# A split first load and three moved weight pieces in a graph attention, graph convolution and LSTM kernel

## The edit

The fourth group of x (16 tiles) is loaded in two transfers of eight tiles, each with a semaphore of its own, and the statistics of its first half are taken before phase A's first tick instead of in tick 1. The transposed adjacency is loaded on the sync engine's queue behind that group, and no longer on ScalarE's queue. Three pieces of the LSTM weights' split are made in GpSimd's turns 2, 3 and 5, where all pieces were made from turn 7 on, the last three behind the last turn.

```diff
+        x_half_in = sem("x_half_in")
...
         def _(sp):
-            for (lo, cnt), arrived in zip(X_GROUPS, x_in):
+            def load(lo, cnt, arrived):
                 sp.dma_start(xs[:, lo:lo + cnt, :].rearrange("p (b u) f -> p b (u f)", u=2),
                              x_v[:, lo // 2:(lo + cnt) // 2, :]).then_inc(arrived, 16)
+
+            for c, (lo, cnt) in enumerate(X_GROUPS):
+                if c == FIRST:
+                    load(lo, cnt // 2, x_half_in)
+                    load(lo + cnt // 2, cnt // 2, x_in[c])
+                    sp.dma_start(adjT_raw[:, :, :], adj_t.rearrange("(p u) n -> p u n", u=2)).then_inc(adjT_in, 16)
+                else:
+                    load(lo, cnt, x_in[c])
...
             pieces = [(p, m, c) for p in range(2, SKIPS + 1) for m in range(2) for c in range(2)]
+            PIECE_TURNS = [2, 3, 5] + list(range(7, PAIRS))
             for q in range(PAIRS):
                 second_norm(q)
                 if q in (4, 6):
                     second_scale(q // 2)
-                if q >= 7:
-                    split_weights(*pieces[q - 7])
-            for piece in pieces[PAIRS - 7:]:
-                split_weights(*piece)
+                if q in PIECE_TURNS:
+                    split_weights(*pieces[PIECE_TURNS.index(q)])
             nc.gpsimd.nop().then_inc(wl_ok, 1)
...
-            act.dma_start(adjT_raw[:, :, :], adj_t.rearrange("(p u) n -> p u n", u=2)).then_inc(adjT_in, 16)
...
             def first_statistics(c, part=0):
 
-                dve.wait_ge(x_in[c], 16)
+                dve.wait_ge(x_half_in if (c, part) == (FIRST, 0) else x_in[c], 16)
...
             nc.vector.tensor_scalar(even_odd(adj_neg), of_pairs(adj_raw), 0.0, MASKED, ALU.is_equal, ALU.mult
                                     ).then_inc(adj_neg_ok, 1)
+            first_statistics(FIRST)
...
-                    for part in range(2):
+                    for part in range(1 if t == 1 else 0, 2):
                         first_statistics(FIRST + t - 1, part)
```

## The computation

```python
def reference(x, adj, L0_gnn_W, L0_gnn_a, L1_gnn_Wg0, ...):
    h = jnp.maximum(_layernorm(x, axis=-1), 0.0)
    x = x + _L0_gnn_ref(h, adj, L0_gnn_W, L0_gnn_a)
    h = jnp.maximum(_layernorm(x, axis=-1), 0.0)
    x = x + _L1_gnn_ref(h, adj, L1_gnn_Wg0, L1_gnn_bg0, L1_gnn_Wg1, L1_gnn_bg1,
                        L1_gnn_Wih, L1_gnn_Whh, L1_gnn_bih, L1_gnn_bhh)
    return x

# _L0_gnn_ref
    Wh = jnp.einsum('bnf,fo->bno', h, W)
    e = (Wh @ a1)[:, :, None] + (Wh @ a2)[:, None, :]
    e = jnp.where(e >= 0, e, ALPHA * e)
    e = jnp.where(adj_matrix[None] == 0, -jnp.inf, e)
    return jnp.einsum('bij,bjo->bio', jax.nn.softmax(e, axis=-1), Wh)

# _L1_gnn_ref
    h = jax.nn.relu(jnp.einsum('ts,bsh->bth', adj, x @ Wg0 + bg0))
    h = jax.nn.relu(jnp.einsum('ts,bsh->bth', adj, h @ Wg1 + bg1))
    for p in range(1, MAX_SKIP + 1):
        nw = Tv // p
        wins = h[:, :nw * p, :].reshape(Bv * nw, p, Hd)
        last = _lstm_last(Wih[p - 1], Whh[p - 1], bih[p - 1], bhh[p - 1], wins)
        h = h.at[:, jnp.arange(nw) * p + (p - 1), :].set(last.reshape(Bv, nw, Hd))
```

## The kernel as it stood

| what | value |
|---|---|
| median of 3 runs | 436.74 us (436.7 to 436.98) |
| the profiled execution | 436.52 us |
| its span in the profile | 434.7 us |
| mean granted TensorE clock | 0.993 |
| TensorE matmul busy | 414.9 us (95%) |
| VectorE busy | 381.7 us (88%) |
| ScalarE busy | 299.4 us (69%) |
| GpSimd busy | 109.5 us (25%) |
| from 10 to 20 us: TensorE, VectorE busy | 6.81 us, 8.65 us |
| from 180 to 200 us: TensorE, VectorE, GpSimd busy | 19.31 us, 19.48 us, 10.12 us |

### One profiled run, no edit

The page is one execution under the profiler, slowest core; times in us unless marked ns, Lnnn a source line. Parts: engine busy times, 40 slices in busy tenths (PEclk is TensorE's granted clock), DMA queues, the critical chain, the costliest instruction groups (busy, mean ns, idle before and its releaser), DMA issues.

```text
span 434.7 us, 7764 instructions
## 1 busy us (share of the span) xinstructions
PE 414.9 (95%) x2471; PEld 366.4 (84%) x2471; DVE 381.7 (88%) x996; ACT 299.4 (69%) x572; POOL 109.5 (25%) x208
## 2 busy tenths in 40 slices
PE   7689999979899999999999999999999999999995
PEld 6477888869899999987788888999999988887884
DVE  5999999997799999999878878978878789889996
ACT  4779999964576766746767776776767765574453
POOL 3578341423679677660000000000000000000000
PEclk9989999999999999999999999999999999999998
DMA  8900000000000000000000000000000000003215
GB/s 262 379 21 2 2 3 0 0 2 0 2 0 2 1 0 0 0 0 2 1 0 2 0 2 0 0 3 2 0 2 0 2 0 1 2 24 100 70 50 146
DMA packets 14437, 11.74 MB, mean 27 GB/s; under 512 B 963, under 2 KB 13894, under 8 KB 14150
## 3 DMA queue, kind: packets, MB, share of 16 engines
q1 hardware_dynamic: 13142, 10.44, 7.5%
q10 hardware_dynamic: 1264, 0.92, 0.7%
HBM read 7.16 MB, written 4.19 MB: 26 GB/s over the span
## 4 chain that ended last, share of the span: by engine, by line
PE 54%; DVE 27%; issue 8%; ACT 4%; POOL 3%; DVEq 2%; DMA 1%; ACTq 0%; POOLq 0%
PE ps L1138 31%; PE ps L1292 12%; PE ps L1296 6%; DVE score L814 5%; DVE score L780 4%; DVE xs L828 3%; DVE stats L729 2%; DVE work L850 2%; DVE stats L770 2%; DVE y L894 1%; ACT s_hi L653 1%; PE ps L1118 1%; POOL v_norm L536 1%; ACT work L689 1%; DMA a<-in_a_gat 1%
## 5 line engine op out<-in xcount | busy, mean ns | idle before, releaser
L689 ACT ACTIVATE work<-ps,bl 128x512 f32<-128x512 f32 (+2 forms) x204 | 111.0, 627 | 25.6 <-PE ps L1296 18.3
L1138 PE MATMUL ps<-h_hi,wl_hi 128*128 128x512 f32 (+3 forms) x252 | 93.6, 371 | 2.1 <-DVE h_lo L877 1.4
L1138 PE MATMUL ps<-h_hi,wl_lo 128*128 128x512 f32 (+3 forms) x252 | 92.8, 368 | 0.0
L1138 PE MATMUL ps<-h_lo,wl_hi 128*128 128x512 f32 (+3 forms) x252 | 92.7, 368 | 0.0
L679 ACT ACTIVATE work<-work 128x512 f32<-128x512 f32 (+2 forms) x56 | 31.5, 570 | 46.2 <-DVE work L992 35.4
L1138 PEld LDWEIGHTS ps<-h_hi,wl_hi 128*128 128x128 f32 x252 | 47.5, 188 | 10.1 <-DVE h_lo L877 2.7
L536 POOL TENSOR_SCALAR v_norm<-xs,scale,shift 128x128 f32<-128x128 f32 x64 | 43.1, 686 | 42.7 <-DVE s_lo L915 36.4
L1138 PEld LDWEIGHTS ps<-h_lo,wl_hi 128*128 128x128 f32 x252 | 47.4, 188 | 6.6
L1138 PEld LDWEIGHTS ps<-h_hi,wl_lo 128*128 128x128 f32 x252 | 47.5, 188 | 5.6
L1292 PE MATMUL ps<-s_hi,wl_hi 128*128 128x512 f32 (+2 forms) x144 | 51.6, 361 | 0.0
L1292 PE MATMUL ps<-s_hi,wl_lo 128*128 128x512 f32 (+2 forms) x144 | 51.2, 358 | 0.0
(11 more groups left out here) (144 smaller groups left out, 936.6 us busy)
## 6 DMA issues: line engine op xcount, KB each, us to landing
result<-xs SPq DMA_DIRECT2D x14, 256.0 KB, 2.3
xs<-in_x SPq DMA_DIRECT2D x3, 1024.0 KB, 12.4
work<-in_w_ih_t SPq DMA_DIRECT2D x1, 1024.0 KB, 12.1
work<-in_w_hh_t SPq DMA_DIRECT2D x1, 1024.0 KB, 11.0
xs<-in_x SPq DMA_DIRECT2D x2, 256.0 KB, 3.4
xs<-in_x SPq DMA_DIRECT2D x1, 512.0 KB, 6.0
adj_raw<-in_adj ACTq DMA_DIRECT2D x1, 256.0 KB, 7.3
adjT_raw<-in_adj_t ACTq DMA_DIRECT2D x1, 256.0 KB, 7.8
```

Of the source, the lines that this page charges most:

```text
L689: nc.scalar.activation(lw[:, par, g, 0:cols], ps[:, 4 * par + g, 0:cols], ACT.Tanh if g == G else ACT.Sigmoid, bias=bl[:, (p - 1) * GATES ...
L1138: ins = nc.tensor.matmul(dst, a, b, start=start and n_ == 0, stop=stop and n_ == 2)
```

## Timing with the edit

New time over old: 0.9963, so close to no change.

The changed kernel takes 435.84 us (median of 22 runs, 434.13 to 437.84), the kernel before 437.08 us (22 runs, 436.46 to 439.0). The ratio is 0.9963, with a 95% interval of 0.9951 to 0.9975, so the change saves 1.6 us, between 1.1 and 2.1 us.

What follows compares the result with a forecast made beforehand. VectorE was taken to set the pace early and, beside GpSimd's weight pieces, to hold up TensorE late. Gains of 1.1 + 0.9 = 2.0 us, less 0.2 us friction, gave 436.74 - 1.8 = 434.9 us, range 433.7 to 436.7 us.

Steps and rivals of the forecast that it cites:

- friction: GpSimd's turns 2, 3 and 5, where the moved weight pieces now sit: 0.2 us taken off the gain.
- The drain's term: After GpSimd's last turn: without weight pieces overlapping VectorE's chain work, three products at 1.73 instead of 0.83 us, about 0.9 us returns.
- The start's term: Before the first score: eight statistics, 1.59 us, move ahead; 1.11 us fits VectorE's idle time, 0.48 us delays it; gain 1.1 us.
- Slower by a late half group and by moved pieces that hold VectorE up: Half lands at 12.5 us, start loses 0.9 us; three pieces stretch VectorE 0.5 us each; 438.2 us; chance of slower 0.07.

## Afterwards

### Why the forecast was right

The forecast was 434.9 us, 1.8 us under the kernel before, from a gain of 1.1 us at the start and 0.9 us in the drain, less 0.2 us for friction. Measured were 435.84 us against 437.08 us, 1.24 us by the medians and 1.6 us (1.1 to 2.1) by the ratio. Direction and mechanism of both terms hold, but that the sum came so near is partly luck: the drain gave more than forecast, and TensorE's clock, which the forecast didn't have, took about as much or more away.

**The main cause of the outcome is the drain.** Three pieces of the weights' split ran on GpSimd behind its last turn, beside VectorE's work on the chain. With these three moved and nothing else changed, the kernel took 435.95 us against 437.27 us, ratio 0.9961, as much as the whole change gave (0.9964 in the same rounds). With three idle pieces put back at that place in the changed kernel, for which nobody waits, the drain went from 29.6 us back to 30.96 us. So it was GpSimd's work beside VectorE's, as forecast, and no wait for the weights. The Trainium skill, page "SBUF — State Buffer", section "SBUF: two separate sides", says that GpSimd and VectorE share one pair of ports, held for a whole instruction, when VectorE has two SBUF inputs or a two-port mode. The traces agree: beside these pieces a VectorE statement with two inputs in SBUF went from 0.68 to 1.10 us, and the one that reads PSUM stayed at 0.68 us.

**The drain's term was mis-sized.** The 0.9 us counted only the three products' excess, 1.73 less 0.83 us. The statement ahead of them (1.10 instead of 0.68 us) and the copy behind them (0.88 instead of 0.43 us) were stretched as well, 1.8 us in all, of which the chain had room for some 0.4 us; the traces show 1.39 us.

**The start's term, 1.1 us, was right in size, but didn't last in every execution.** The half group landed in time (its statistics began at 10.59 us without a wait). The first score slipped by 0.56 us, of which 0.2 us was there before the moved statistics, so by about 0.4 us where 0.48 us was forecast, and VectorE was 1.01 us ahead by tick 2. In the first profile of the changed kernel 0.95 us of this were left at turn 15. But with the start changed alone, the kernel took 436.80 us against 437.27 us, 0.5 us better. Its profile has the 1.05 us at 18.5 us and has lost them at 37.4 us, since TensorE's granted clock fell to half during a wait of 2.97 us and stayed there while it worked, until 32.5 us.

**The friction, put at 0.2 us, was nothing in four profiles and 0.54 us in a fifth.** In the first profile the moved pieces cost nothing: the lead over the kernel before was 0.98 us ahead of turn 0 and 0.97 us at turn 7, behind all three of them, and GpSimd's waits in turns 2, 3 and 5 took them up. But in turn 5 the moved subtraction starts within 0.02 us of a VectorE statement with both inputs in SBUF. In four profiles GpSimd's one was stretched (about 1.29 us instead of 0.74 us) and VectorE's kept its 0.7 us. In a fifth, with transposes filled into TensorE's waits, VectorE's took 1.27 us, and from turn 5 to turn 7 it was 0.54 us longer. How often each happens isn't known.

**The missing term is TensorE's clock.** Where both traces have the work in the same stages at full clock or with a half clock that is off the path (in the profile of the kernel before it lies at 22.8 to 26 us, in a tick of 6.39 us, where the tick ahead took 6.38 us), the change gives 2.34 us: 0.95 us of the start and 1.39 us of the drain. A further profile of the same changed kernel had half the clock at 11 to 15, 21 to 25 and 96 to 100 us, lost 0.54 us and 1.63 us to the first and last, and its span was 434.6 instead of 432.3 us. With the waits filled with idle transposes in both kernels, their medians lie 2.54 us apart (434.72 and 437.26 us). So of 2.34 us, or of 2.54 us, the 1.6 us of the ratio leave 0.7 to 0.9 us that the changed kernel loses in the average of the runs. The traces name half clock as the main part; that all of it goes there isn't shown, and the filled runs of the changed kernel are only six.

Why the changed kernel pays more for it is shown in part. TensorE's wait of 3.0 us for VectorE ends at 21.28 us in the kernel before and at 26.6 us with the earlier statistics. The half clock behind the first costs nothing, in two profiles with the old start: the tick over it takes 6.39 us, as at full clock. Two of the five profiles with the new start, one with the start changed alone and one with idle pieces behind the last turn, have half clock from about 25.6 to 32.5 us, where a tick took 6.14 and 6.10 us instead of 4.81 us: 1.3 us lost, more than the start's whole gain. How often each place is hit stays open.

The kernel before pays in a way of its own. In the profile of the kernel with the pieces moved alone, and in that of the kernel before with filled waits, TensorE ran at its lower rate up to 14 us, and VectorE was 1.87 us late at tick 1. The granted clock doesn't record it: with the pieces alone, runs at 435.26 and 437.01 us both had 0.995. This fits the group of runs of the kernel before around 438.5 us, about 1.9 us above its fastest, but none of those was traced.

**Slower by a late half group and by moved pieces that hold VectorE up** was the strongest way to the other side, with 438.2 us. The first half didn't come: there was no wait for the load. The second came only in the one profile with 0.54 us, where three times 0.5 us had been assumed. Whether the split of the load and the new place of the transposed adjacency were needed for that wasn't tried; only the whole start was tested.

### What to carry to other kernels

Work on GpSimd that nobody waits for can still be on the path: look at what VectorE does beside it, sum the stretch of every SBUF statement in that run, and move the work to turns whose waits are longer than it is. Check there too what VectorE does at that moment: a piece that fits a wait can still stretch a statement of the chain. A gain in a stage where TensorE waits for others should be checked against the granted clock of several executions, as one profile can show all of it or nothing. Where medians differ less than the traces, trace several runs, the longer ones too: here the mean granted clock didn't sort them, and the durations of equal statements found the lost time.

### What was not expected of the hardware

- The granted clock halved after waits of TensorE of 1.8 to 3.0 us: after 2.00 us of idle time up to 9.12 us (half from 11.2 us on; with filled waits after 1.82 us up to 9.27 us, half from 11.5 us), during a wait of 2.97 us up to 26.61 us (half from 25.7 to 32.5 us), and after 2.11 us up to 95.11 us (half from 96.5 us). The Trainium skill, page "TensorE: Matmul & The Clock Gate", section "What's actually happening", gives this clock two levels, 1.2 and 2.4 GHz; the traces agree, eight equal transposes took 1.03 us at full and 1.91 us at half clock.
- In other executions the same waits passed with a full clock: the first profile of the changed kernel has a wait of 2.98 us at 26.66 us and no half clock in the whole attention block.
- In two profiles the granted clock is recorded as 1.00 from the start, while the first matmuls run at the lower rate up to 14 us: the pair of 128x512 score matmuls took 2.07 us at 10.7 us, and 1.12 us in the kernel before. The durations are the surer sign at the start of a span.
- The stretch goes both ways: GpSimd's four normalising statements of a turn take 1.74 us at turns 0 to 4 and 3.36 us beside VectorE's full load in phase B.
- Which of two statements is stretched can change between executions: a GpSimd subtraction and a VectorE statement with two SBUF inputs, started within 0.02 us of each other, took 1.29 and 0.69 us in one profile and 0.74 and 1.27 us in another.
